# One instruction stream for embedding blocks and image pairs in a vision transformer layer

**Profile.** One profiled execution on the slowest core, in us unless ns is written; L12 is line 12 of the kernel. 1 busy time (PEld: TensorE's weight loads), 2 busy tenths in 40 slices (PEclk: granted clock), 3 DMA queues, 4 the chain that ended last, 5 costly groups with the idle time before them and its releaser, 6 DMA issues.

```text
span 527.1 us, 13646 instructions
## 1 busy us (share of the span) xinstructions
PE 451.1 (86%) x4154; PEld 407.2 (77%) x4155; DVE 262.5 (50%) x697; ACT 193.7 (37%) x489; POOL 231.7 (44%) x526
## 2 busy tenths in 40 slices
PE   5899999999976979897978967018999999999993
PEld 3699999999975757665655755018999999999993
DVE  5785756657534856666766663871212222221221
ACT  2224344343327655565555542002222222222220
POOL 3033343433333554655556553364345454454312
PEclk9799999999997655657566575556999999999997
DMA  8855656656322121212212220213556655655530
GB/s 235 260 209 181 209 194 195 205 205 209 115 96 70 51 62 51 69 54 63 63 55 66 54 72 22 70 38 90 140 147 169 177 140 154 174 161 154 160 114 5
DMA packets 34504, 65.35 MB, mean 124 GB/s; under 512 B 5046, under 2 KB 22902, under 8 KB 34474
## 3 DMA queue, kind: packets, MB, share of 16 engines
q1 hardware_dynamic: 31256, 58.99, 37.6%
q0 software_dynamic: 3072, 5.76, 3.9%
q10 hardware_dynamic: 146, 0.22, 0.2%
HBM read 52.66 MB, written 13.03 MB: 125 GB/s over the span
## 4 chain that ended last, share of the span: by engine, by line
PE 59%; DMA 12%; SPq 10%; issue 7%; DVE 5%; POOL 4%; ACT 1%; DVEq 0%; POOLq 0%
PE s_ps L735 17%; PE p_ps L746 11%; DMA token_rows<-row 10%; PE p_ps L597 7%; PE o_ps L554 7%; PE s_ps L554 5%; SPq L472 3%; SPq L475 3%; PE p_ps L603 3%; SPq L483 2%; DVE row L1085 2%; DMA w_sb<-wtok 2%; POOL tile_v L402 2%; PE j_ps L722 1%; PE j_ps L677 1%
## 5 line engine op out<-in xcount | busy, mean ns | idle before, releaser
L735 PE MATMUL s_ps<-gT,x_mem 97*128 97x128 f32 (+1 forms) x768 | 93.7, 279 | 0.9 <-ACT gT L878 0.9
L735 PEld LDWEIGHTS s_ps<-gT,x_mem 97*128 97x128 f32 (+1 forms) x768 | 92.3, 195 | 1.6 <-ACT gT L878 1.6
L872 ACT ACTIVATE qk_all<-s_ps 128x384 f32<-128x384 f32 x64 | 31.4, 491 | 114.8 <-PE s_ps L735 114.8
L1294 DVE TENSOR_TENSOR qk_all<-p_ps,b_sb 128x192 f32<-128x192 f32 x32 | 11.4, 357 | 115.1 <-PE p_ps L746 115.1
L746 PE MATMUL p_ps<-w_sb,qk_all 128*128 x384 | 67.5, 326 | 0.0
L650 PE MATMUL p_ps<-cst,pr 128*128 128x128 f32 x192 | 43.8, 391 | 25.8 <-POOL pr L911 25.4
L650 PEld LDWEIGHTS p_ps<-cst,pr 128*128 128x128 f32 x192 | 32.8, 201 | 38.9 <-issue 30.7
L746 PEld LDWEIGHTS p_ps<-w_sb,qk_all 128*128 128x128 f32 x384 | 61.6, 190 | 0.0
L677 PE MATMUL j_ps<-wproj_sb,oT 96*128 96x200 f32 (+1 forms) x128 | 46.9, 511 | 2.5 <-ACT oT L837 1.8
L1036 DVE TENSOR_REDUCE sqr<-sq 121x128 f32<-121x1024 f32 x25 | 48.0, 1919 | 1.2 <-ACT sq L780 1.2
L983 POOL DMA_INDIRECT out<-qk_all,s_at x32 | 32.3, 1011 | 29.4 <-POOL s_at L980 29.4
(11 more groups left out here) (159 smaller groups left out, 762.8 us busy)
## 6 DMA issues: line engine op xcount, KB each, us to landing
x_mem<-w SPq DMA_DIRECT2D x32, 576.0 KB
x_mem<-xcol SPq DMA_DIRECT2D x25, 512.0 KB, 3.3
token_embed<-emb SPq DMA_DIRECT2D x24, 292.0 KB, 2.2
vb<-token_embed SPq DMA_DIRECT2D x64, 73.5 KB
w_sb<-w SPq DMA_DIRECT2D x24, 192.0 KB, 2.6
w_sb<-wtok SPq DMA_DIRECT2D x8, 336.0 KB, 6.1
token_rows<-row SPq DMA_DIRECT2D x64, 39.0 KB
hin<-token_embed SPq DMA_DIRECT2D x64, 38.3 KB
```

What stands on the lines that cost most here:

```text
L735: mm = pe.matmul(h_ps[t.par][hb][:, i * TILE:(i + 1) * TILE], w1s[t.par][0:kr, k, f * 128:(f + 1) * 128], gT[0:kr, k, :], start=(k == 0), ...
L872: act.activation(hT[t.par][:, hb * FH:(hb + 1) * FH, :].rearrange("p f t -> p (f t)"), h_ps[t.par][hb][:, 0:FH * TILE], ACT.Gelu).then_inc ...
```

**Starting point.**

| | before |
|---|---|
| median of 3 runs | 530.4 us (529.96 to 531.41) |
| profiled execution | 529.0 us, span 527.1 us |
| TensorE matmul busy | 451.1 us (86%) |
| VectorE busy | 262.5 us (50%) |
| ScalarE busy | 193.7 us (37%) |
| GpSimd busy | 231.7 us (44%) |
| mean granted TensorE clock | 0.829 of full |

**Task.**

```python
h = tokens(x)            # 5 shifted copies, 16x16 patches, layernorm over 3840, then @ W + b
q, k, v = split(layernorm(h) @ w_attn + b_attn)          # 12 heads of 16, 49 tokens an image
h = h + softmax(q @ k.T / 4) @ v @ w_proj + b_proj
n = layernorm(h)
p = softmax(n @ Ws + bs); e = argmax(p)                   # 8 experts, one for each token
h = h + max(p) * (gelu(n @ W1[e] + b1[e]) @ W2[e] + b2[e])
```

**Modification.** The two loops become one sequence. Every engine walks the blocks, unrolled, and after a block step runs each pair step whose tokens are ready two block steps before. PSUM is divided anew: two banks for scores, two for the embedding, and the banks of the blocks' projections and transposes are also those of the pairs' transposed probabilities and projection, with waits for each other's readers. The scores are issued in two parts around the projection of an earlier pair, with heads laid out three to a bank half, so that VectorE does one maximum and one subtraction for all heads. The row of a pair gets four buffers. Order inside the bodies changes on ScalarE (projection copies come last) and on GpSimd (the division comes last, one step earlier).

```diff
+def attention_steps(block_body, pair_body):
+    pair = -1
+    for block in range(-3, BLOCKS + 2):
+        block_body(fixed_steps(block, BLOCKS))
+        while pair < PAIRS + 3 and (block == BLOCKS + 1 or last_block(pair + 1) + 2 <= block):
+            pair_body(fixed_steps(pair, PAIRS))
+            pair += 1
...
+def last_block(p):
+    return min(BLOCKS - 1, (p * PAIR_TOKENS + SPAN - 1) // 128)
...
-        row = [sb(f"row{i}", [128, ROW]) for i in range(2)]
+        row = [sb(f"row{i}", [128, ROW]) for i in range(4)]
...
-        y_ps, t1_ps, qk_ps, v_ps = (o_ps, s_bank[3]), j_ps, p0_ps, p1_ps
+        y_ps, t1_ps, qk_ps, v_ps = (y0_ps, y1_ps), j_ps[:, 256:512], p0_ps, p1_ps
...
             def turn(b):
                 pe.wait_ge(xn_done, b.n + 1)
                 at_least(pe, xnT_done, b.n)
+                at_least(pe, h1_done, projected[0])
...
             def project_qkv(b):
                 at_least(pe, v_sb, b.n)
+                at_least(pe, pt_sb, 2 * turned[0])
...
+            def first_scores(p):
+                for ready in (qa_done, qb_done, ka_done, kb_done):
+                    pe.wait_ge(ready, p.n + 1)
+                at_least(pe, ssub, p.n)
+                scores(p, 0, 2).then_inc(s_half, 1)
+            def last_scores(p):
+                pe.wait_ge(s_half, p.n + 1)
+                scores(p, 1, 1).then_inc(s_mm, 1)
...
             def turn_probs(p):
+                pe.wait_ge(qk_sb, projected_blocks[0])
+                pe.wait_ge(v_sb, projected_blocks[0])
                 pe.wait_ge(p_done, p.n + 1)
...
             def project(p):
                 pe.wait_ge(oT_done, p.n + 1)
+                pe.wait_ge(xnT_done, projected_blocks[0])
...
                 if p := pair(0):
-                    scores(p)
+                    first_scores(p)
                 if p := pair(-3):
                     project(p)
+                if p := pair(0):
+                    last_scores(p)
...
-                for src, mx in zip(head_scores(), heads_of(smx)):
-                    dve.tensor_reduce(mx.rearrange("p (r e) -> p r e", e=2), src, AX, ALU.max).then_inc(smax, 1)
+                dve.tensor_reduce(mx, src, AX, ALU.max).then_inc(smax, 1)
...
-                at_least(dve, row_out[p.par], p.half * 32)
+                at_least(dve, row_out[p.ring], p.quad * 32)
```

More of the change, by code:

```diff
@@ L34 @@
 SPAN = SEQ + SLOT
-FULL = 4
+STACK = HG // 2
 VROW = HG * 2 * DH
@@ L139, in at @@
         return Step(n, n // 2, n % 2, n // 4, n % 4, n // 8, n % 8) if 0 <= n < count else None
[L140 to L147, removed]
     return at
@@ L265, in build @@
         oT = sb("oT", [HALF + 1, 2, 128])
-        row = [sb(f"row{i}", [128, ROW]) for i in range(2)]
+        row = [sb(f"row{i}", [128, ROW]) for i in range(4)]
         lscaled = sb("lscaled", [128, EXPERTS])
         logits = sb("logits", [128, PAIRS, EXPERTS])
-        s_ps = ctx.enter_context(nc.psum_tensor("s_ps", [128, 4 * 512], F32))
-        s_bank = [s_ps[:, i * 512:(i + 1) * 512] for i in range(4)]
-        p0_ps, p1_ps, o_ps, j_ps = (bank(n) for n in ("p0_ps", "p1_ps", "o_ps", "j_ps"))
+        s_ps = ctx.enter_context(nc.psum_tensor("s_ps", [128, 2 * 512], F32))
+        s_bank = [s_ps[:, i * 512:(i + 1) * 512] for i in range(2)]
+        p0_ps, p1_ps, o_ps, j_ps, y0_ps, y1_ps = (
+            bank(n) for n in ("p0_ps", "p1_ps", "o_ps", "j_ps", "y0_ps", "y1_ps"))
         pt_ps, pj_ps = (p0_ps, p1_ps), j_ps[:, 0:EXT]
-        y_ps, t1_ps, qk_ps, v_ps = (o_ps, s_bank[3]), j_ps, p0_ps, p1_ps
-        c1_ps, c0_ps, fold_ps = s_bank[0], s_bank[1], s_bank[2]
+        y_ps, t1_ps, qk_ps, v_ps = (y0_ps, y1_ps), j_ps[:, 256:512], p0_ps, p1_ps
+        c1_ps, c0_ps, fold_ps = s_bank[0], s_bank[1], o_ps
         ws_sum, wp_ws = fold_ps[0:HALF, 400:400 + EXPERTS], fold_ps[:, 416:416 + 2 * EXPERTS].rearrange("p (k e) -> p k e", k=2)
@@ L367, in build @@
         qa_done, qb_done, ka_done, kb_done = sem("qa_done"), sem("qb_done"), sem("ka_done"), sem("kb_done")
+        s_half = sem("s_half")
         s_mm, smax, ssub, exp_done, den_done, rden_done, p_done, pt_mm, pt_sb = (
@@ L374, in build @@
             sem("lscaled_done"), sem("lg_done"))
-        row_out = [sem(f"row_out{i}") for i in range(2)]
+        row_out = [sem(f"row_out{i}") for i in range(4)]
         r_step = sem("r_step")
@@ L452, in block_body @@
                     load_first_layer()
-                if b := block(-3):
+                if b := block(-2):
                     store_embedding(b)
@@ L456, in block_body @@
                     load_second_layer(b)
-            blocks_loop(sp, block_body)
             def load_pair(p):
[L462 to L468, removed]
+                if p.n == 0:
+                    sp.wait_ge(pads_done, 1)
+                for b in range(p.n * PAIR_TOKENS // 128, ((p.n + 1) * PAIR_TOKENS - 1) // 128 + 1):
+                    sp.wait_ge(emb_out[b % 4], 16 * (b // 4 + 1))
                 at_least(sp, h1_done, p.n - 3)
@@ L483, in store_rows @@
                     sp.dma_start(rows_dram[bass.ds(p.n * PAIR_TOKENS + a * SEQ, SEQ), :],
-                                 row[p.par][a * SLOT:a * SLOT + SEQ, :]).then_inc(row_out[p.par], 16)
+                                 row[p.ring][a * SLOT:a * SLOT + SEQ, :]).then_inc(row_out[p.ring], 16)
             def body(pair):
-                if p := pair(2):
+                if p := pair(0):
                     load_pair(p)
@@ L490, in body @@
                     store_rows(p)
-            pairs_loop(sp, body, block_body, lambda i: 0 if i < 0 else 3)
+            attention_steps(block_body, body)
             sp.wait_ge(eid_done, 1)
@@ L506, in _ @@
             tiles_loop(sp, tile_body)
+            for i in range(4):
+                sp.wait_ge(row_out[i], 32 * (PAIRS // 4))
             for i in range(2):
-                sp.wait_ge(row_out[i], 32 * (PAIRS // 2))
                 sp.wait_ge(res_out[i], 16 * (TILES // 2))
@@ L558, in tokens @@
                           start=True, stop=True).then_inc(tok_mm, 1)
+            projected, turned, projected_blocks = [0], [0], [0]
             def turn(b):
@@ L605, in project_qkv @@
                 mm.then_inc(qkv_mm, 1)
+                projected_blocks[0] = b.n + 1
             def block_body(block):
@@ L619, in block_body, with scores @@
                         fold_router()
[L621 to L625, removed]
+            def scores(p, first, n):
+                for i in range(n):
+                    q, k = ((qa, ka), (qb, kb))[i]
+                    slot = (first + 2 * i) * 2 * SEQ
+                    for a in range(2):
+                        for r in range(2):
+                            row0 = (2 * first + r) * 32
+                            mm = pe.matmul(s_bank[r][a * SLOT:(a + 1) * SLOT, slot:slot + 2 * SEQ],
+                                           q[p.par][row0:row0 + 32, a * SEQ:a * SEQ + SLOT],
+                                           k[p.par][row0:row0 + 32, a].rearrange("k e t -> k (e t)"), start=True, stop=True)
+                return mm
+            def first_scores(p):
                 for ready in (qa_done, qb_done, ka_done, kb_done):
@@ L628, in scores @@
                 at_least(pe, ssub, p.n)
[L629 to L639, removed]
+                scores(p, 0, 2).then_inc(s_half, 1)
+            def last_scores(p):
+                pe.wait_ge(s_half, p.n + 1)
+                scores(p, 1, 1).then_inc(s_mm, 1)
             def turn_probs(p):
-                if isinstance(p.n, int) and p.n == 0:
-                    pe.wait_ge(qk_sb, BLOCKS)
-                    pe.wait_ge(v_sb, BLOCKS)
+                pe.wait_ge(qk_sb, projected_blocks[0])
+                pe.wait_ge(v_sb, projected_blocks[0])
                 pe.wait_ge(p_done, p.n + 1)
+                turned[0] = p.n + 1
                 for half in range(2):
@@ L654, in mix @@
             def mix(p):
-                if isinstance(p.n, int) and p.n == 0:
-                    pe.wait_ge(hb_done, BLOCKS)
                 pe.wait_ge(pair_in[p.ring], 64 * (p.quad + 1))
                 at_least(pe, oT_done, p.n)
-                for hp in range(HG):
-                    if hp % (HG // 2) == 0:
-                        pe.wait_ge(pt_sb, 2 * p.n + 1 + hp // (HG // 2))
+                if p.n == 0:
+                    pe.wait_ge(wpw_sb, 1)
+                for at_pr in range(HG):
+                    if at_pr % STACK == 0:
+                        pe.wait_ge(pt_sb, 2 * p.n + 1 + at_pr // STACK)
+                    hp = at_pr % STACK * 2 + at_pr // STACK
                     row0, half = hp % 3 * 2 * DH, hp // 3
@@ L665, in mix @@
                         mm = pe.matmul(o_ps[row0:row0 + 2 * DH, at:at + SEQ], vb[p.ring][:, a, hp, :],
-                                       prT[p.par][:, hp, a * SLOT:a * SLOT + SEQ], start=True, stop=True)
+                                       prT[p.par][:, at_pr, a * SLOT:a * SLOT + SEQ], start=True, stop=True)
                 mm.then_inc(pv_mm, 1)
```

(64 more changed lines are left out.)

**Forecast.** TensorE work of some 216 us (VectorE 185 us) plus shared-bank waits was to bound the merged stretch: 25 x 9.1 us, 7 x 4.2 us and 15 us drain give 272 us, 39 us less; less a few for clock, 495 us (478 to 520).

**Effect.** Change in run time: +1.1%.

The changed kernel took 535.8 us (median of 4 runs, 534.8 to 537.3) beside 530.2 us before (528.0 to 531.4, with a fourth run added): a ratio of 1.0113, with a 95% interval of 1.0071 to 1.0155. It is about 1% slower, where 495 us was forecast. The profiled execution took 535.3 us, its span is 533.5 us.

What follows compares the result with a forecast made beforehand.

Steps and rivals of the forecast that it cites:

- 7.85 us of TensorE work for a block with its pair: Merged stretch: TensorE work at full clock, 5.05 us for a block and some 2.8 us for a pair.
- the new waits: Merged stretch: waits added by shared PSUM banks, put at some 1.3 us per block beside a pair.
- 4.2 us for each further pair: Merged sequence: time for each of 7 pairs beyond the 25 that run beside a block.
- The sum: Blocks and pairs merged: 25 x 9.1 us, 7 further pairs at 4.2 us, 15 us to drain, giving 272 us.
- 9.1 + 4.2 + 15: End of the merged part: 9.1 us a block with its pair, 4.2 us a further pair, 15 us to drain.
- The prediction's way to the other side: Merged stretch at about 0.62 of full clock: 348 us in place of 311, kernel about 567 us; slower had chance 0.08.
- The row wait: Pairs' stretch before: residual add waits 30.5 us in 21 pairs for the row store of two pairs ago; change removes it.

**Why the prediction was wrong.**

**The main cause: the order of the scores.** The change also split the scores of a pair in two parts and put the second part behind the projection of an earlier pair on TensorE. With that one order put back, and everything else of the change kept, the kernel took 493.7 us in place of 535.8 us. Those 42.2 us are more than the whole gain that was forecast (from 530.4 to 495 us).

**How it costs.** VectorE can take the maximum only when all scores are there, and it makes the maximum, the subtraction and then the residual add in that order. The projection ahead of the last scores waits for ScalarE's copy of the mixed values. So a late copy delays the scores, the scores delay the residual add, and the next block's turn waits for that. The trace of the changed kernel shows 0.67 us of idle TensorE ahead of the projection, 0.79 us ahead of the turn, and 9.84 us for a block with its pair. With both parts of the scores ahead of the projection these are 0.18 us, no wait, and 8.53 us. In steps with a pair alone the loop closes on itself, because the exponentials stand ahead of the copies on ScalarE. At full clock, from one projection to the next, such a step took 4.74 us with the scores split, with TensorE idle for 1.03 us ahead of the second projection, and 3.42 us with the scores together.

**The step that failed.** The prediction booked 7.85 us of TensorE work for a block with its pair and put the new waits at some 1.3 us, which made 9.1 us, and 4.2 us for each further pair. It foresaw that the projection waits behind the copies of a block and the next turn behind the residual add. It had no term for the split of the scores: that the last scores, behind the projection, take over its wait and hand it on to the maximum, the subtraction and the residual add. The step measured 9.84 us, so some 2.0 us of waits, and 8.53 us with the scores together, some 0.7 us. From one block to the next across a further pair it took 15.78 us (135.58 to 151.36 us), so 5.9 us for that pair; with the scores together 13.28 us, so 4.75 us. From the sixth to the last block, with six further pairs, the prediction's terms make 19 x 9.1 + 6 x 4.2 = 198 us; the changed kernel took 228.8 us, and the one with the scores together 200.8 us.

**Two more terms were off, in opposite directions.** The sum booked a pair beside every block. The first five blocks have none: they took 27.9 us where 5 x 9.1 = 45.5 us were booked. The pairs left over run at the end. From the last block's first matmul to the last logits the changed kernel took 57.2 us, where 9.1 + 4.2 + 15 = 28.3 us were booked. With the scores together the two stretches took 29.0 and 43.4 us, 16.5 us less and 15.1 us more than booked. That this kernel lands near 495 us is therefore in part luck.

**The clock.** The prediction's way to the other side was a merged stretch at 0.62 of full clock, and about 567 us. It did not come: the stretches of the changed kernel between 60 and 270 us show 0.89 to 0.97 of full clock. Half clock came behind the waits of some steps with a pair alone (the next block's 16 embedding matmuls behind one took 4.40 us, otherwise 2.79 us) and in the last pairs, where 300 to 330 us shows 0.50. So the order of the scores did not act through the clock alone: 28.0 of the 42.2 us lie between the sixth and the last block, where steps of 9.84 and 8.53 us both ran at full clock. Another 13.8 us lie behind it, where both kernels fall to half clock; what the loop and what the clock costs there is not told apart. The two are mixed also with all pairs behind all blocks: a pair took 5.70 us with the scores split, all at half clock, and 4.72 us with the scores together, where rounds at half clock took 5.32 us and at full clock 3.53 us. The Trainium skill, "TensorE: Matmul & The Clock Gate", Part 1, has two levels, half and full; the trace agrees, with 1.35 and 0.70 us for the same four matmuls. A value between 0.50 and 1.00 is the mean of a stretch.

**What was right.** Merging does gain: 24.8 us with the scores together (518.5 to 493.7 us), and 11.7 us even with them split (547.5 to 535.8 us). The row wait is gone: 30.5 us of idle time ahead of 21 residual adds before, 0.0 us ahead of 16 after. What it is worth by itself was not run; without the merging and with the scores together, the rest of the change took 518.5 us beside 530.7 us before. ScalarE's order is a second, smaller cost: with the mixed values copied ahead of the block's projections the kernel took 520.2 us in place of 535.8 us. Both edits in one kernel were not run, so whether the two gains add is open; with the scores together only 0.18 us of that wait is left in a step.

**Why there is a split at all.** The change gives the scores two PSUM banks in place of four. The two parts write the same two banks from different rows of the array, and in the program the second waits for the first. The Trainium skill, "PSUM — Partial Sum Buffer", section "PSUM bank collisions raise a hardware error", says that writes from different row tiles into one bank and quadrant collide, which would be a reason for that wait; no run here shows it. What the runs show is the price of that wait when nothing fills it: 5.2 us of idle weight loading in 19 pairs, 0.27 us each, with the scores together. With the projection in that place the kernel took 42.2 us more.

**What to carry to other kernels.**

When work is put into a gap of an engine that runs in order, ask what that work waits for: everything behind it inherits the wait, and if the wait's source hangs on what stands behind, the gap has become a loop. Sum the loop (here projection, last scores, maximum, subtraction, exponentials, copies: 4.74 us for a pair alone at full clock, where 3.42 us were enough without it) as well as the busy times, for a step is no shorter than its longest loop. Book the steps of a merged schedule one by one, with its start and its tail.

**What was unexpected of the hardware.**

A TensorE that is almost never idle can stay at half clock. With all pairs behind all blocks and the scores split it was busy 28.50 us of 30 at 0.50 of full clock; with the scores together it was busy 26.54 us of 30 and was granted 0.72. The busy share counts the time of slowed matmuls, so it fell as the engine did more: 327 matmuls against 360 in the same stretch. What decides which level is granted is not shown here.
